# Attention with two heads side by side in the halves of TensorE's rows, and values products issued for two units at a time

**Profile.** How to read it: one execution, slowest core, us unless ns; L and a number is a source line. 1 busy time by engine, 2 the same in 40 slices (tenths; PEclk the granted TensorE clock), 3 DMA queues, 4 the chain that set the end, 5 groups by cost and what they waited for, 6 DMA issues and landing times. The chain is left out here.

```text
span 3810.5 us, 84541 instructions
## 1 busy us (share of the span) xinstructions
PE 3519.2 (92%) x23080; PEld 1963.3 (52%) x23080; DVE 3247.0 (85%) x8290; ACT 2066.8 (54%) x2694; POOL 1345.2 (35%) x1750
## 2 busy tenths in 40 slices
PE   8999999999958999999999999999999899687998
PEld 7888888888842333333333333333333588232444
DVE  7888888887858889888888888888988598797998
ACT  2332223322213667667666676666766422686876
POOL 3444444444441222222222222222122244564777
PEclk9999999999977999999999999999999999899999
DMA  2222222222245445455455554545543587000333
GB/s 90 100 87 84 96 100 100 100 80 91 96 112 94 80 76 94 83 86 91 78 93 83 87 90 78 91 84 84 93 76 60 174 285 255 6 0 12 110 110 121
DMA packets 202633, 363.12 MB, mean 95 GB/s; under 512 B 22912, under 2 KB 123008, under 8 KB 202240
## 3 DMA queue, kind: packets, MB, share of 16 engines
q1 hardware_dynamic: 202496, 361.79, 41.0%
HBM read 208.08 MB, written 152.04 MB: 95 GB/s over the span
## 5 line engine op out<-in xcount | busy, mean ns | idle before, releaser
L724 ACT ACTIVATE p_prob<-p_ps_s 128x1024 f32<-128x1024 f32 (+2 forms) x1280 | 1145.5, 936 | 543.8 <-PE p_ps_s L868 542.7
L782 DVE CUSTOM_DVE_ANT_0 p_ps_a<-p_ps_a,p_mask 128x128 f32<-128x128 f32 (+3 forms) x2048 | 975.6, 511 | 179.8 <-PE p_ps_a L845 165.4
L845 PE MATMUL p_ps_a<-p_k,p_q 96*128 96x512 bf16 (+3 forms) x3072 | 888.9, 336 | 74.6 <-DVE p_mx L782 44.6
L689 POOL TENSOR_SCALAR_AFFINE_SELECT p_prob<-p_prob 128x512 f32<-128x512 f32 x512 | 324.9, 635 | 1399.5 <-ACT p_prob L724 1399.1
L845 PEld LDWEIGHTS p_ps_a<-p_k,p_q 96*128 96x128 bf16 x3072 | 292.0, 97 | 868.3 <-DVE p_mx L782 600.0
L868 PE MATMUL p_ps_s<-p_q,p_k 99*128 99x512 bf16 (+3 forms) x3072 | 708.4, 328 | 16.3 <-ACT p_mrow L713 5.7
L786 DVE TENSOR_REDUCE p_mx<-p_ps_a 128x1 f32<-128x512 f32 x1024 | 696.1, 686 | 30.1 <-PE p_ps_a L845 25.5
L884 PE MATMUL p_ps_o<-p_prob,p_v 128*17 128x512 f32 (+3 forms) x6144 | 651.1, 493 | 2.6 <-ACT p_osb L733 2.3
L868 PEld LDWEIGHTS p_ps_s<-p_q,p_k 99*128 99x128 bf16 x3072 | 275.4, 98 | 146.9 <-ACT p_mrow L713 20.9
L1331 PE MATMUL p_ps_gu<-yt,wgt 128*128 (+3 forms) x768 | 235.0, 388 | 69.4 <-DVE p_z L1440 31.9
L375 PE MATMUL p_ps_y<-p_w2h,p_gh 128*128 128x256 f32 x1024 | 291.7, 285 | 0.7 <-DVE p_gl L288 0.7
(11 more groups left out here) (171 smaller groups left out, 6011.4 us busy)
## 6 DMA issues: line engine op xcount, KB each, us to landing
scratch_qk<-p_qkp SPq DMA_DIRECT2D x128, 384.0 KB, 2.6
p_q<-scratch_qk SPq DMA_DIRECT2D x384, 128.0 KB, 4.3
p_k<-scratch_qk SPq DMA_DIRECT2D x384, 128.0 KB, 7.2
scratch_h<-p_h SPq DMA_DIRECT2D x64, 512.0 KB, 3.9
scratch_o<-p_osb SPq DMA_DIRECT2D x128, 256.0 KB, 4.7
p_o<-scratch_o SPq DMA_DIRECT2D x32, 1024.0 KB, 7.1
p_h<-scratch_h SPq DMA_DIRECT2D x64, 512.0 KB, 4.5
scratch_v<-p_vsb SPq DMA_DIRECT2D x32, 544.0 KB, 3.6
```

The lines of the kernel that those rows point to most:

```text
L689: nc.gpsimd.affine_select(out=part, in_=part, compare_op=ALU.is_ge, fill=0.0, base=0, pattern=[[0, HG], [1, P]], channel_multiplier=-1).th ...
L724: nc.scalar.activation(prob[u % NP][:, heads[0]:heads[-1] + 1, c0:] .rearrange("p (a b) n -> p a b n", a=2), ps_s[:, pair_bank(k, at), :, ...
L782: nc.vector.tensor_tensor_reduce(src, src, mask[:, CH - w:], 1.0, NEG, ALU.add, ALU.max, dst).then_inc(a_read, 1)
L845: nc.tensor.matmul(ps_a[:, t % NA, 0:w], qst[k][0:SR, qb // 4, hh, P * (qb % 4):P * (qb % 4) + P], kst[k][0:SR, kc, hh, 0:w], start=True, ...
```

**Starting point.**

- median of 3 runs: 3810.07 us (3808.64 to 3814.43)
- the profiled execution: 3812.77 us, span 3810.5 us, mean granted clock 0.975
- PE busy: 3519.2 us (92%)
- VectorE (DVE) busy: 3247.0 us (85%)
- ScalarE (ACT) busy: 2066.8 us (54%)
- GpSimd (POOL) busy: 1345.2 us (35%)
- masked maxima, L782: x2048, 975.6 us, mean 511 ns
- plain maxima, L786: x1024, 696.1 us, mean 686 ns
- first product, L845, bf16, 96 rows: x3072, 888.9 us, mean 336 ns (512 columns alone 383 ns, from 1500 to 2500 us); weight loads mean 97 ns
- second product, L868, bf16, 99 rows: x3072, 708.4 us, mean 328 ns (512 columns alone 379 ns); weight loads mean 98 ns
- values, L884: x6144, 651.1 us, mean 493 ns
- tokenizer product of 512 columns, L376, float32r: x512, 202.1 us, mean 395 ns

**Task.**

```python
# x: 16 images of 64 channels, 64 x 64, cut into 2 x 2 patches: 16 x 1024 tokens of 256 values
h = tokenizer(x)                      # 256 -> 1024 (gelu) -> 256, then a layer norm
n = layernorm(h)
q, k, v = heads(n @ Wq.T), heads(n @ Wk.T), heads(n @ Wv.T)      # 16 heads of 16 values
scores = einsum('bhqd,bhkd->bhqk', q, k) / sqrt(16)
scores = where(key > query, -inf, scores)                         # causal, 1024 x 1024
h = h + (softmax(scores) @ v).reshape(tokens, 256) @ Wo.T
h = h + quantized_ffn(layernorm(h))   # 256 -> 704 (gate, up) -> 256, one scale over all tokens
```

**Patch.**

- The projections leave q and k as two float32r parts (a high part and the rest) instead of three bfloat16 parts; each goes to a new scratch tensor. The tokenizer stage has two VectorE operations fewer for each block of them.
- q and k of attention are float32r in three slots of 16 rows (48 rows, 51 with the maxima). Two of the four heads lie in partitions 0 to 63 and two in 64 to 127, so a product of one head uses one half of the array's rows, and products of the two halves are issued alternately.
- The first job works on pairs of tiles, one tile for each half, with three banks as before. There are 38 tiles a step: 30 of 512 columns, of which 6 put several narrow diagonal blocks in one bank, and 8 of 384. The mask is now added by TensorE: for each diagonal block two products with a 0/1 matrix (`pick`) and a small mask, 64 columns a block. VectorE only takes maxima with a plain reduction.
- The tiles are dealt out anew over the units, and the values products of units u - 3 and u - 2 are both issued behind the scores of unit u, in odd units only.

```diff
@@ -32,8 +32,9 @@
 NEG = -3.0e38
 VW = DK + 1
 PARTS = 3
-SLOTS = 6
+SLOTS = 3
 SR = SLOTS * DK
+HALF = 64
 
 
 def ftile(t):
...
@@ -93,8 +95,7 @@
         ve = sb("ve", [P, 2, TT])
         rstd = sb("rstd", [P, 2, TT])
         nth, ntl = sb("nth", [P, KT, CH], F32R), sb("ntl", [P, KT, CH], F32R)
-        qkp = sb("qkp", [P, 4, PARTS, CH], BF16)
-        rest = sb("rest", [P, 4, CH])
+        qk2 = sb("qk2", [P, 4, 2, CH], F32R)
         vsb = sb("vsb", [P, G, TT, HG, VW])
         ps_h = pb("ps_h", [P, 2, CH])
         ps_y = pb("ps_y", [P, TT, D])
...
@@ -154,9 +153,9 @@
 
             def store_projections(j):
                 for m in range(4):
-                    sp.wait_ge(part3, 4 * j + m + 1)
-                    sp.dma_start(S["qk"][m // 2, j, :, m % 2].rearrange("a p n -> p a n"), qkp[:, m])\
-                        .then_inc(qk_st[m], 16)
+                    sp.wait_ge(rest1, 4 * j + m + 1)
+                    sp.dma_start(S["qkr"][m // 2, :, m % 2, :, bass.ds(CH * j, CH)]
+                                 .rearrange("a p n -> p a n"), qk2[:, m].bitcast(F32)).then_inc(qk_st[m], 16)
                 sp.wait_ge(v_out, 2 * j + 2)
                 sp.dma_start(S["v"][j].rearrange("g p n -> p g n"), vsb[:].rearrange("p g t h d -> p g (t h d)"))\
                     .then_inc(v_st, 16)
@@ -205,7 +204,7 @@
                     act.wait_ge(p_ready, 6 * j + m + 3)
                     if not first:
                         act.wait_ge(qk_st[m], 16 * j)
-                    nc.scalar.copy(qkp[:, m, 0, :], ps_p[:, m % 2, :]).then_inc(part1, 1)
+                    nc.scalar.copy(qk2[:, m, 0, :], ps_p[:, m % 2, :]).then_inc(part1, 1)
 
             act.wait_ge(rows_in, 16 * ROW_LOADS)
             act.wait_ge(consts, 2)
@@ -267,11 +266,14 @@
             dve.memset(vsb[:], 1.0).then_inc(consts, 1)
 
             def cut_weight(n):
-                w, wh, wl = WEIGHTS[n]
+                w, wh, wl = (tensor[:] for tensor in WEIGHTS[n])
+                if n == 2:
+                    w = w.rearrange("p k (x s e) -> p (k x) e s", s=HALF // 2, e=2)
+                    wh, wl = (tensor.rearrange("p k (x e s) -> p (k x) e s", s=HALF // 2, e=2) for tensor in (wh, wl))
                 dve.wait_ge(w_in[n], 16)
-                nc.vector.tensor_copy(wh[:], w[:]).then_inc(w_cut_h, 1)
+                nc.vector.tensor_copy(wh, w).then_inc(w_cut_h, 1)
                 dve.wait_ge(w_cut_h, n + 1)
-                nc.vector.tensor_tensor(wl[:], w[:], wh[:].bitcast(F32), ALU.subtract).then_inc(w_cut, 1)
+                nc.vector.tensor_tensor(wl, w, wh.bitcast(F32), ALU.subtract).then_inc(w_cut, 1)
 
             def cut_x(i):
                 dve.wait_ge(x_in, 16 * (i + 1))
@@ -321,22 +323,10 @@
                     .then_inc(nt_cut, 1)
 
             def cut_qk(j):
-
-
-                def rest_of(m):
+                for m in range(4):
                     dve.wait_ge(part1, 4 * j + m + 1)
-                    nc.vector.tensor_tensor(rest[:, m, :], ps_p[:, m % 2, :], qkp[:, m, 0, :],
+                    nc.vector.tensor_tensor(qk2[:, m, 1, :], ps_p[:, m % 2, :], qk2[:, m, 0, :].bitcast(F32),
                                             ALU.subtract).then_inc(rest1, 1)
-
-                rest_of(0)
-                for m in range(4):
-                    dve.wait_ge(rest1, 4 * j + m + 1)
-                    nc.vector.tensor_copy(qkp[:, m, 1, :], rest[:, m, :]).then_inc(part2, 1)
-                    if m < 3:
-                        rest_of(m + 1)
-                    dve.wait_ge(part2, 4 * j + m + 1)
-                    nc.vector.tensor_tensor(qkp[:, m, 2, :], rest[:, m, :], qkp[:, m, 1, :],
-                                            ALU.subtract).then_inc(part3, 1)
 
             cut_weight(0)
             cut_x(0)
@@ -479,22 +469,23 @@
         + [(1, kb, P * (kb - 4)) for kb in range(4, 8)]
 
 
-    A_WIDTH = {(qb, kc): CH if qb // 4 > kc else P * (qb % 4 + 1) for qb in range(8) for kc in range(qb // 4 + 1)}
-    by_width = {w: [(*tile, hh) for tile, width in A_WIDTH.items() if width == w * P for hh in range(HG)]
-                for w in (1, 2, 3, 4)}
-    A_SLOTS = [[by_width[w].pop() for w in ((1, 4, 3, 4, 4) if c0 == 0 else (2, 4, c0 // P))]
-               for _, _, c0 in B_UNITS]
-    A_TILES = [tile for slot in A_SLOTS for tile in slot]
-    A_FIRST = [sum(len(slot) for slot in A_SLOTS[:u]) for u in range(UNITS)]
+    FULL = [("full", qb, j) for qb in range(4, 8) for j in range(2)]
+    WIDE = [("diag", qb, j) for qb in (3, 7, 2, 6) for j in range(2)]
+    BOTH = [("diag", 1, None), ("diag", 5, None), ("diag", 0, None)]
+    KINDS = {"f": FULL, "w": WIDE, "b": BOTH}
+    A_SLOTS = [[KINDS[kind].pop() for kind in kinds]
+               for kinds in ("fw", "f", "f", "b", "fw", "fw", "fw", "fw", "fw", "ww", "b", "b")]
+    A_TILES = [(*slot, e) for slots in A_SLOTS for slot in slots for e in range(2)]
+    A_FIRST = [2 * sum(len(slots) for slots in A_SLOTS[:u]) for u in range(UNITS)]
     TURN_AFTER = 5
     UNIT_PAIRS = [1 if c0 >= CH // 2 else 2 for _, _, c0 in B_UNITS]
     PAIRS = sum(UNIT_PAIRS) + 1
     TURN_AT = sum(UNIT_PAIRS[:TURN_AFTER + 1])
     DIAGONAL = [u for u, (c, kb, _) in enumerate(B_UNITS) if kb // 4 == c]
-    Q_PART = [0, 0, 0, 1, 1, 2]
-    K_PART = [0, 1, 2, 0, 1, 0]
+    Q_PART = [0, 0, 1]
+    K_PART = [0, 1, 0]
     NB = 4
-    LOADS = 2 * SLOTS + 1
+    LOADS = 4 * SLOTS + 1
     NP = 4
     LAG = 2
     NA = 3
@@ -509,20 +500,22 @@
         def sem(name):
             return ctx.enter_context(nc.semaphore("p2_" + name))
 
-        qst = [sb(f"q{n}", [P, 2, HG, CH], BF16) for n in range(NB)]
-        kst = [sb(f"k{n}", [P, 2, HG, CH], BF16) for n in range(NB)]
+        qst = [sb(f"q{n}", [P, 2, SEQ], F32R) for n in range(NB)]
+        kst = [sb(f"k{n}", [P, 2, SEQ], F32R) for n in range(NB)]
         vst = [sb(f"v{n}", [P, 2, TT, HG, VW]) for n in range(NB)]
         prob = [sb(f"prob{n}", [P, HG, CH]) for n in range(NP)]
         osb = sb("osb", [P, 2, CH])
-        mask = sb("mask", [P, CH])
+        pick = sb("pick", [P, 2, P], BF16)
+        mask = sb("mask", [P, 2, 4, HALF], BF16)
+        ones = sb("ones", [PARTS, 2 * SEQ])
         ident = sb("ident", [P, P], BF16)
         mx = sb("mx", [P, 2, UNITS, HG])
         nmax = sb("nmax", [P, 8, HG])
         mrest = sb("mrest", [P, 8, HG])
-        mpart = sb("mpart", [P, 8, PARTS, HG], BF16)
+        mpart = sb("mpart", [P, 8, 2, PARTS, 2], BF16)
         zero = sb("zero", [P, 1])
         credit = sb("credit", [P, 1])
-        mrow = sb("mrow", [PARTS * HG, 2 * CH], BF16)
+        mrow = sb("mrow", [PARTS * HG, 2 * CH])
         FULL = FF // P
         REST = FF - FULL * P
         wg, wu, wd = sb("wg", [P, FT, D]), sb("wu", [P, FT, D]), sb("wd", [P, KT, FF])
...
@@ -583,9 +578,17 @@
             per = HG // UNIT_PAIRS[u]
             return range(per * half, per * half + per)
 
-        def max_slot(qb, kc):
-
-            return qb + 4 * kc
+        def before(t):
+
+            return t - NA if t >= NA else max(x for x in range(len(A_TILES)) if x % NA == t) - len(A_TILES)
+
+        def by_half(tile):
+
+            return tile[:].rearrange("p q (e j) -> p q e j", e=2)
+
+        def a_width(qb):
+
+            return P * (qb % 4 + 1)
 
         def turn_bank(i):
 
@@ -597,30 +600,31 @@
 
                 for st, w, part in ((qst[k], 0, Q_PART), (kst[k], 1, K_PART)):
                     for slot in range(SLOTS):
-                        src = S["qk"][w, bass.ds(2 * b, 2), part[slot], k // 2,
-                                      64 * (k % 2):64 * (k % 2) + 64, :]
-                        sp.dma_start(st[DK * slot:DK * slot + DK].rearrange("d c h n -> d c (h n)"),
-                                     src.rearrange("c (d h) n -> d c (h n)", h=HG)).then_inc(loaded[k], 16)
+                        for e in range(2):
+                            row = HALF * e + DK * slot
+                            first = HALF * (k % 2) + 32 * e
+                            src = S["qkr"][w, part[slot], k // 2, first:first + 32, bass.ds(SEQ * b, SEQ)]
+                            sp.dma_start(st[row:row + DK].bitcast(F32), src.rearrange("(d j) n -> d j n", j=2))                                .then_inc(loaded[k], 16)
                 sp.dma_start(vst[k][:].rearrange("p c t h d -> p c (t h d)"),
                              S["v"][bass.ds(2 * b, 2), k].rearrange("c p n -> p c n")).then_inc(loaded[k], 16)
 
             def max_rows(k, at):
 
                 sp.wait_ge(s_read, at + 3)
-                for part in range(PARTS):
-                    sp.dma_start(qst[k][SR + part:SR + part + 1],
-                                 mrow[HG * part:HG * part + HG, :].rearrange("h (c n) -> h c n", c=2))\
-                        .then_inc(rows_in[k], 16)
+                for e in range(2):
+                    row = HALF * e + SR
+                    sp.dma_start(qst[k][row:row + PARTS].bitcast(F32).rearrange("a j n -> a (j n)"),
```

(188 more changed lines are left out.)

**Forecast.** TensorE and VectorE were both taken to bind attention, each waiting for the other through three banks. 22 + 6.2 + 0.8 = 29 us a step, 1.2 more than now, 75 us over 64 steps: 3880 us, range 3690 to 4020.

**Outcome.** New time over old: 1.116, so slower.

The changed kernel took 4260.34 us (median of 4 runs, 4237.91 to 4304.66) against 3810.0 us: 1.118 times as long, and 1.116 (95% interval 1.1107 to 1.1213) by the three faster runs, whose median is 4251.03 us. Executions of one kernel can fall into a faster and a slower group: the profiled execution of the changed kernel is its longest, with a mean granted clock of 0.855 where the others had 0.865 to 0.874, so its times lie some 1% high, and kernels are compared by their faster runs.

A forecast was written before the change was run, and what follows sets the result against it.

The forecast's parts named there:

- Streaming nearly halved: In attention, TensorE's streaming: some 15 us become about 8, plus 1 us for the masks.
- The idle behind the blocks: VectorE idle at values blocks: 1.35 us for each of four wide, 0.4 for each of two narrow, 6.2 us a step.
- VectorE's own work: VectorE's reductions in attention: 30 of 0.60 us and 8 of about 0.48, 22 us a step against 24.9 before.
- The mask products: Mask products behind the diagonal tiles in attention delay VectorE by perhaps 0.8 us more a step.
- the estimate of 29 us a step: Attention step: 22 + 6.2 + 0.8 us, 1.2 more than now, or 75 us over 64 steps.
- The forecast's rival: Attention: TensorE catches up, block idle about 3 us, step 25.5 us, kernel 3665 us; chance 0.35 for faster by over 0.2%.
- The tokenizer loses VectorE work that TensorE does not wait for: Tokenizer stage: dropped VectorE work does not matter to the time, only attention does; no size given.
- the time from the last buffer filled ahead of the block to the first behind it: Around two grouped values units: about 2 us of TensorE, with scores ahead and refill behind some 3.2 us.

**Why the prediction was wrong.**

The forecast was 3880 us, in a range of 3690 to 4020, and slower. The direction was right; the size was far off: 4260.34 us.

**The main cause of the 450 us is TensorE's clock, which the forecast did not have as a term.** It took full clock for granted, as in the kernel before (1.00 in attention). In the changed kernel the granted clock switches between 2.4 and 1.2 GHz and is low for 46% of attention. Attention is 64 steps of 36.9 us on average; by a straight line through the steps, 30.5 us would be left without the low time, which makes 6.4 us x 64 = 410 us, an estimate. The test bears this out: with the first product of a pair of tiles issued twice more where TensorE can have to wait for a bank, which only adds work, the clock rose from 0.75 to about 0.93 and the kernel fell from 4260.34 to 4025.69 us. Its steps at full clock took 31.2 us, and by that figure the low clock cost 365 us.

**The clock falls because TensorE became faster than its partner.** Two heads now stream side by side, and in the stretches of tiles and scores TensorE's weight loads wait for VectorE about every 0.6 us, for 0.2 to 0.4 us at a time. In these stretches the clock fell; in the blocks of values it came back, too late for most of the widest blocks. "Streaming nearly halved" was counted in the forecast as slack, harmless at worst, and it was the harm. The Trainium skill ("TensorE: Matmul & The Clock Gate", Part 1: The HAM clock gate) says that "the default state is throttled, and activity releases the throttle"; the trace agrees: of the 3 us ahead of a rise, values took up 75% on average, ahead of a fall 2%. It is not the new shape of the products alone: with VectorE's reductions cut to 64 columns the same products ran at 0.97, and the kernel took 3655.91 us.

What exactly in the pauses lowers the clock is not shown. It is not their sum: from 1900 to 2400 us the weight loads of the first product waited 194.6 us for VectorE in the kernel before, at a clock of 1.00, and 113.1 us in the changed one, at 0.75. Nor is it a single long stop: between 1250 and 3300 us no gap between the changed kernel's products reaches 1 us, while the kernel before has one of 1.2 to 1.5 us in most rounds of its loop and keeps its clock. The edits that raised it changed how much TensorE streams between its stops (repeated products, shorter reductions on VectorE) and how evenly the blocks of values are spread (one unit at a time).

**Together the halves and the grouping cost more than each by itself.** With only the values grouped in the kernel before, it took 3962.72 us, 149 more, at full clock. With everything but the grouping, the changed kernel took 3956 us in its two lower runs, 142 more (3988.46 us as the median of all four). The sum would be 4105 us; both together took 4251 by the faster runs. Grouping makes one long wait out of two short ones, and at the low clock a block of two full-width units takes 3.5 us instead of 1.84 in the trace; in one case shown VectorE stood idle for 3.15 us instead of 1.33.

**The idle behind the blocks was about right, at full clock.** The forecast said 1.35 us behind a wide block of two; where the clock was full, the trace with the repeated products shows 1.33 and 1.17. These waits end with a mask product, so they already hold some of the masks' delay, which the forecast added on top; that the two agree so well is in part luck. The two other terms were too small. VectorE's own work was put at 22 us a step and came to 23.0. The mask products were put at 0.8 us and cost 1.3: in the kernel with repeated products and the grouping undone, the step at full clock went from 29.6 to 28.3 us without them. So the estimate of 29 us a step stands against 30.5 by the fit; that alone would have been inside the range.

**The way to the faster side did not open.** The forecast's rival had TensorE catch up so quickly that VectorE's idle shrinks to 3 us a step. It was 13.9 us of the 36.9. By the kernel's code, three banks and pairs of tiles let TensorE run no more than three tiles ahead, so the rest of its speed went into pauses.

**"The tokenizer loses VectorE work that TensorE does not wait for" was wrong** in the small. In 700 us of that stage TensorE waited 34.1 us for normalised tokens, whose way leads through VectorE, and that wait vanished: the stage got 59 us shorter. The terms of the profiled execution are then 410 for the clock, 2.5 us x 64 = 160 for the longer step at full clock, less 59: 511 us, against 492 measured.

Left open, besides what in the pauses lowers the clock: what holds the step at 26.5 us when VectorE's reductions are short, and the last 0.3 us a step between the ungrouped kernel without masks at full clock (28.3) and the kernel before (28.0), which are not tied to one thing.

**What to carry to other kernels.**

A product made faster on an engine that must then wait for another can cost its clock, and the clock slows all the engine's other work as well: before making TensorE faster, look at which engine paces it, and forecast the granted clock as a term of its own. Two work blocks issued as one save little if a consumer lives on a buffer shorter than the block with the work around it (here 1.84 us for two units at once against 2 x 0.98, 0.12 us saved): compare the time from the last buffer filled ahead of the block to the first behind it, which the forecast put at some 3.2 us, with what the filled banks last, about 1.8. When a group nobody touched gets longer in the profile, read the clock line first.

**What the hardware showed that was not expected.**

- More products made the kernel faster: about 1700 added, 225 to 235 us gained, while the granted clock rose from 0.75 to about 0.93.
- The clock was low for 46% of attention though no gap between TensorE's products reached 1 us there.
- TensorE's loop branch took 0.22 us in the kernel before, 0.34 to 0.37 us in the changed one, and 3.3 to 3.8 us in every round of one variant; each long one was followed by 20 to 38 us at 1.2 GHz.
- Products of the two halves of the rows do run side by side: the records of a pair start 3 ns apart (median), and the next pair begins 0.23 us after one of 512 float32r columns at the earliest, 0.31 us as a rule. The Trainium skill ("TensorEngine Tiling (Array Packing)", Key Properties) states that different tiles can load weights and multiply in parallel; the trace agrees.
